# An attention and routed feed-forward kernel: the second K projected in the start, the engine orders of the start and of bodies 0 to 2 rewritten, constant matmuls at the beginning

## The chip, the cores and the metric

The kernel runs on one core of a Trainium2 chip. The metric is the device time of one execution in microseconds (us), as the median of the runs. The engines are TensorE (PE; its weight loads are PEld), VectorE (DVE), ScalarE (ACT), GpSimd (POOL) and SyncE (SP), which here only issues DMAs. Each has a queue of its own that it works off in order, and the queues meet through semaphores.

## The reference

There are 32 x 64 = 2048 tokens of 512 features. Cross-attention with 32 query heads and 8 K/V heads comes first, and then a small routed feed-forward part with a gate:

```python
q = rope(layernorm(x) @ Wq)              # 32 heads of 128
k = rope(ctx @ Wk); v = ctx @ Wv         # 8 heads of 128, four query heads share one
logits = 30 * tanh(q . k * 0.088 / 30)   # 64 x 64 for each batch and head
weights = softmax(where(mask, logits, -1e30))
x = x + (weights @ v) @ Wo
x = x + ffn(layernorm(x))                # routing to 8 of 128 slots, gate
```

## The kernel before

Every float32 operand of the large products is split in two float16 halves, a high one (a cast on ScalarE) and a low one (the rest, a subtraction on VectorE or GpSimd), and each product is made of three passes: high x high, high x low, low x high. A projection of one head over a group is so 4 feature chunks x 3 passes = 12 matmuls of 512 columns.

The tokens are cut in 4 groups of 512 (`NG = 4`), and the work in 32 bodies of one K/V head and one group each: body n makes the attention of its own pair, and on TensorE the projections of the next pair, m = n + 1, and the Wo product of the pair before, n - 1. Bodies 0 to 23 go head by head through the four groups. Body 0 has no Wo product yet. A start ahead of body 0 projects q, k and v of pair 0. Bodies 0 and 1 also carry the layernorm, transposes and splits of groups 2 and 3 (`ln = n + 2`).

The order of every engine is written by hand. On TensorE a body is: scores (`score`), then for each of four heads h a query projection (`project_q`), a Wo product (`project_o`), and for h < 2 the sums of the softmax (`sums`); at h = 3 the K projection (`project_k`); then `values` of the first half, `project_v`, `values` of the second half. In body 0 `project_v` stands ahead of both `values`. A query is rotated by three VectorE products out of PSUM (`rotate_products`) and a sum (`rotate_sum`), which GpSimd makes for the heads in `POOL_SUMS`; ScalarE casts it (`q_high`) and GpSimd subtracts (`q_low`). The next scores wait for the last low halves of q and k. K is rotated in the same buffer `rot_c`/`rot_s`, slot 0, as the even queries.

The softmax: ScalarE's tanh and exp, GpSimd's mask product (`mask_keys`), TensorE's sums, VectorE's reciprocal (`inverse_sum`), a DMA to DRAM and two back that spread it (`spread` on SP's queue), GpSimd's product (`probabilities`), and a cast and a low half (`p_high`, `p_low`).

The layernorm: VectorE's `tile_statistics` and `variance`, which ends with two operations of four columns (`veps`, `mneg`), GpSimd's power and shift (`inverse_root`), and the normalisation (`normalise` on ScalarE, for two tiles of group 0 on VectorE). The float32 result is transposed on TensorE into PSUM banks that it shares with `values` (`pv_ps`) and the Wo product (`out_ps`), and copied out and split by `xt_high` (ScalarE) and `xt_low` (VectorE). Until `xt_low` is through, those banks aren't free: this is the wait for xT in bodies 0 and 1. The context arrives transposed and is split by `ctx_high` and `ctx_low`.

Weights of a head are four chunks of 1280 columns. The first head's come in six pieces (`FIRST_W`), split in the start and, for the last two (part of Wo), in body 0. From body 1 on, a body splits one chunk at its end (`split_chunk_hi`, `split_w_lo`) out of the one buffer `w_raw`; bodies in `TWO_CHUNKS` split a second one in their middle. `late_chunk(n)` is the chunk that body n ends with. SP loads a chunk once the one before it is split.

## Time and profile before

| | |
|---|---|
| median of 3 runs | 1145.69 us (1145.56 to 1145.9) |
| the profiled execution | 1144.21 us, span 1142.4 us |
| TensorE busy | 1063.2 us, 93% of the span |
| TensorE weight loads | 553.1 us, 48%, beside the matmuls |
| VectorE, GpSimd, ScalarE busy | 868.8, 465.2, 386.3 us (76%, 41%, 34%) |
| mean granted clock of TensorE | 0.98 |
| bytes moved by DMA | 53.13 MB, 47 GB/s in the mean |

The rows and the text read the same execution: times are microseconds from the start of its span. In the timeline a row is one instruction, or several of one kind merged (x24), with its start and duration, the engine, the line of the kernel, output and inputs, and in brackets the engine's idle time before it with what ended it. The granted clock (PEclk) is the share of full speed, 2.4 GHz, that TensorE had in a stretch: 0.50 is its low level, 1.2 GHz.

### The profile page before, as it was taken

The numbers are of one execution on the slowest core, as the hardware profiler recorded it, in microseconds if no ns is written. First come the engines' busy times: TensorE is split into PE (matmuls) and PEld (weight loads), VectorE is DVE, ScalarE is ACT, GpSimd is POOL, SyncE is SP. The second block draws the span as 40 slices with busy tenths as digits, with TensorE's granted clock in tenths as the row PEclk, the third lists the DMA queues.
The fourth block names the chain that finished last, engine by engine and source line by source line (L and its number), as shares of the span: only waits on it lengthen the run. The fifth ranks groups of instructions, "written<-read, shape, count | busy, mean of one in ns | idle before, by whom it ended". The sixth has DMA issues, their size and how long they took to land.

```text
span 1142.4 us, 18350 instructions
## 1 busy us (share of the span) xinstructions
PE 1063.2 (93%) x7400; PEld 553.1 (48%) x7400; DVE 868.8 (76%) x1303; ACT 386.3 (34%) x665; POOL 465.2 (41%) x367
## 2 busy tenths in 40 slices
PE   5757999999999999999999999999999999998886
PEld 3343445555555445555555555554445544554443
DVE  5856778777877778778878878878768948758587
ACT  4353333333323233333333333333223232332324
POOL 1575344443344443333344444343433344243425
PEclk8888999999999999999999999999999999999998
DMA  9001111111111111111111111111120000000003
GB/s 376 22 20 42 51 57 42 43 43 42 29 34 42 43 42 43 43 42 43 41 35 43 42 34 43 43 42 56 43 68 20 11 11 19 19 1 20 19 1 147
DMA packets 45860, 53.13 MB, mean 47 GB/s; under 512 B 3792, under 2 KB 37200, under 8 KB 45136
## 3 DMA queue, kind: packets, MB, share of 16 engines
q1 hardware_dynamic: 44336, 49.65, 13.3%
q10 hardware_dynamic: 1440, 2.30, 0.6%
q8 instruction: 59, 0.97, 0.3%
q14 instruction: 25, 0.20, 0.1%
HBM read 47.48 MB, written 4.46 MB: 45 GB/s over the span
## 4 chain that ended last, share of the span: by engine, by line
PE 65%; DVE 20%; POOL 3%; issue 3%; ACT 3%; DMA 2%; SPq 0%; DVEq 0%; ACTq 0%
PE proj_ps L366 32%; PE out_ps L366 20%; DVE rot_s L1236 5%; PE pv_ps L436 4%; PE score_ps L414 3%; DVE rot_c L1233 2%; DVE attn L1199 2%; DVE rot_c L1241 2%; DMA rden<-rden_d 1%; PE score_ps L422 1%; PE pv_ps L366 1%; POOL qT L1087 1%; POOL e L1128 1%; DVE xn L1369 1%; DVE rden_c L1272 1%
## 5 line engine op out<-in xcount | busy, mean ns | idle before, releaser
L366 PE MATMUL proj_ps<-xT,w 128*128 128x512 f16 x1524 | 353.9, 382 | 4.3 <-DVE rot_s L1236 4.3
L366 PE MATMUL out_ps<-w,attn 128*128 128x512 f16 x1536 | 352.0, 379 | 0.2 <-DVE w L1199 0.2
L366 PEld LDWEIGHTS out_ps<-w,attn 128*128 128x128 f16 x1536 | 149.7, 98 | 182.8 <-issue 4.3
L366 PEld LDWEIGHTS proj_ps<-xT,w 128*128 128x128 f16 x1524 | 142.8, 99 | 183.6 <-issue 23.5
L1087 POOL TENSOR_TENSOR qT<-rot_c,qT 128x512 f16<-128x512 f32 x128 | 151.4, 1183 | 166.8 <-ACT qT L800 166.8
L1233 DVE TENSOR_TENSOR rot_c<-proj_ps,cos_q 128x512 f32<-128x512 f32 x128 | 87.6, 684 | 157.0 <-PE proj_ps L366 156.9
L1236 DVE TENSOR_TENSOR rot_s<-proj_ps,sin_q 64x512 f32<-64x512 f32 x256 | 176.1, 688 | 3.4
L1123 POOL TENSOR_TENSOR e<-e,mask 128x512 f32<-128x512 f32 x64 | 80.3, 1278 | 228.4 <-ACT e L919 228.4
L815 ACT CAST prob<-e 128x512 f16<-128x512 f32 x64 | 39.5, 618 | 364.5 <-POOL e L1128 364.5
L1128 POOL TENSOR_TENSOR e<-e,rden 128x512 f32<-128x512 f32 x64 | 82.5, 1288 | 189.9 <-DMA rden<-rden_d 189.9
L800 ACT CAST qT<-rot_c 128x512 f16<-128x512 f32 x128 | 78.8, 615 | 178.8 <-DVE rot_c L1241 164.4
L1241 DVE TENSOR_TENSOR rot_c<-rot_c,rot_s 128x512 f32<-128x512 f32 x153 | 134.0, 876 | 5.3
L366 PE MATMUL proj_ps<-w,cT 128*128 128x128 f16 x1536 | 94.9, 223 | 9.4 <-DVE xT L1228 9.4
L1199 DVE SCALAR_TENSOR_TENSOR attn<-pv_ps,attn 128x512 f16<-128x512 f32 x128 | 82.1, 683 | 23.0 <-ACT attn L821 22.4
L366 PEld LDWEIGHTS proj_ps<-w,cT 128*128 128x128 f16 x1536 | 89.5, 100 | 16.3 <-DVE xT L1228 9.9
L1290 DVE SCALAR_TENSOR_TENSOR x_res<-out_ps,x_res 128x512 f32<-128x512 f32 x128 | 87.4, 683 | 11.4 <-PE out_ps L366 11.1
L366 PE MATMUL proj_ps<-cT,w 128*128 128x512 f16 x372 | 85.4, 379 | 0.9 <-DVE rot_s L1236 0.8
L1132 POOL TENSOR_TENSOR prob<-e,prob 128x512 f16<-128x512 f32 x64 | 85.2, 1332 | 2.2 <-ACT prob L815 2.2
L821 ACT ACTIVATE attn<-pv_ps 128x512 f16<-128x512 f32 x128 | 69.2, 592 | 40.0 <-PE pv_ps L436 40.0
L436 PE MATMUL pv_ps<-prob,v 64*128 64x256 f16 x768 | 53.7, 273 | 15.0 <-DVE attn L1199 12.8
L1272 DVE RECIPROCAL rden_c<-score_ps 128x128 f32<-128x128 f32 x64 | 60.6, 947 | 0.6 <-PE score_ps L422 0.6
L366 PEld LDWEIGHTS proj_ps<-cT,w 128*128 128x128 f16 x372 | 36.1, 98 | 44.8 <-issue 1.8
(199 smaller groups left out, 887.0 us busy)
## 6 DMA issues: line engine op xcount, KB each, us to landing
w_raw<-weights_dram SPq DMA_DIRECT2D x28, 640.0 KB, 4.0
rden<-rden_d SPq DMA_DIRECT2D x128, 128.0 KB, 2.9
x_res<-x_dram SPq DMA_DIRECT2D x3, 1024.0 KB, 16.4
out_dram<-x_res SPq DMA_DIRECT2D x12, 256.0 KB, 2.0
w<-weights_dram SPq DMA_DIRECT2D x2, 640.0 KB, 11.4
cT<-ctx_t_dram SPq DMA_DIRECT2D x4, 256.0 KB, 5.0
x_res<-x_dram ACTq DMA_DIRECT2D x4, 256.0 KB, 5.2
cT<-ctx_t_dram SPq DMA_DIRECT2D x1, 1024.0 KB, 12.8
```

What stands on the lines that cost most here:

```text
L366: last = nc.tensor.matmul(out_ap, a, b, start=i == 0, stop=i == len(terms) - 1)
L436: last = nc.tensor.matmul(pv_ps[j][:, cols], v[rows, a, 2 * f + pp, :], prob[rows, b, f, cols], start=i == 0, stop=i == 2)
L800: nc.scalar.copy(qT[:, 0, h, :], rot_c[:, h % 2, :]).then_inc(q_hi, 1)
L1087: nc.gpsimd.tensor_tensor(qT[:, 1, h, :], rot_c[:, h % 2, :], qT[:, 0, h, :], ALU.subtract).then_inc(q_lo, 1)
L1123: nc.gpsimd.tensor_tensor(by_batch(e[:, f, :]), by_batch(e[:, f, :]), over_batches(mask01[:, :]), ALU.mult).then_inc(masked, 1)
L1128: nc.gpsimd.tensor_tensor(e[:, f, :], e[:, f, :], rden[:, f, :], ALU.mult).then_inc(probs, 1)
L1132: nc.gpsimd.tensor_tensor(prob[:, 1, f, :], e[:, f, :], prob[:, 0, f, :], ALU.subtract).then_inc(p_lo, 1)
L1199: return nc.vector.scalar_tensor_tensor(out=dst, in0=src, scalar=scale, in1=hi, op0=ALU.mult, op1=ALU.subtract)
L1233: nc.vector.tensor_tensor(by_batch(rot_c[:, slot, :]), by_batch(bank[:, :]), over_batches(cos), ALU.mult)
L1236: last = nc.vector.tensor_tensor(by_batch(rot_s[to, slot, :]), by_batch(bank[of, :]), over_batches(sin[of, :]), ALU.mult)
L1241: return nc.vector.tensor_tensor(rot_c[:, slot, :], rot_c[:, slot, :], rot_s[:, slot, :], ALU.add)
L1290: nc.vector.scalar_tensor_tensor(out=tile, in0=out_ps[p % 2][:, :], scalar=1.0 / (A_SCALE * W_SCALE), in1=tile, op0=ALU.mult, op1=ALU.add) ...
```

## The change

- TensorE begins with 30 constant float32 matmuls of 128 columns (`WARM_UP`). `project_k` of pair 1 moves from body 0 to the end of the start, behind the transposes of group 1. The K of pairs 0 and 1 is rotated in the buffer `rden` instead of `rot_c`/`rot_s` (`k_rot_pair`). In body 0 the transposes of group 2 stand behind the third query instead of the fourth, and `project_v` between the two `values`, as in the other bodies.
- VectorE: in the start all statistics of group 0 and its variance stand ahead of the weight splits, tiles 2 and 3 are normalised ahead of the third split, K's rotation stands behind two query rotations, and K's low half ahead of the fourth; the second K's rotation ends the start. The two small operations of each variance, the copy of the mask and the tables made of it go to GpSimd. In body 0 the split of the fifth first-weight piece comes over from GpSimd.
- GpSimd: `POOL_SUMS` loses (0, 3), (1, 3) and (2, 3) and gains (0, 2). The context split of group 1 is cut in halves; that of group 2 moves from the end of body 0 into body 1, behind its first `q_low`, and the last half of group 3's from the end of body 1 behind the mask products of body 2. In body 0 the first `probabilities` stand ahead of the second `q_low` instead of behind the third.
- ScalarE: its casts follow these orders; the high half of the context of group 2 is cast early in body 1, and the last split of first weights stands at the end of body 0.
- Weights: `TWO_CHUNKS` is (2, 10, 23) instead of (1, 2, 23). Body 1 splits chunk 4 alone, body 2 chunks 5 and 6, bodies 3 to 9 one each, and body 10 catches up with two. The second chunk's low half is made in two halves, at h = 1 and h = 2.

```diff
-POOL_SUMS = frozenset({(0, 1), (0, 3), (1, 1), (1, 3), (2, 1), (2, 3)})
+POOL_SUMS = frozenset({(0, 1), (0, 2), (1, 1), (2, 1)})
+WARM_UP = 30
...
+        def k_rot_pair(m):
+            return (rden[:, 0, :], rden[:, 1, :]) if m < 2 else rot(0)
...
-        TWO_CHUNKS = (1, 2, GROUP_MAJOR - 1)
+        TWO_CHUNKS = (2, 10, GROUP_MAJOR - 1)
         def late_chunk(n):
-            return {1: 5, 2: 7}.get(n, n + AHEAD + (n == GROUP_MAJOR - 1))
+            return n + CHUNKS - 1 + len([d for d in TWO_CHUNKS if d <= n])
...
                 if n == 1:
-                    sp.wait_ge(ctx_split, NG - 1)
+                    sp.wait_ge(ctx_split, NG)
                     sp.dma_start(c_raw[:, :], ctx_t[:, NG - 1, PART // 2:PART]).then_inc(c_in[NG - 1], 16)
...
             def project_q(m, parity, g, h):
                 if h == 0:
-                    wait(pe, k_read, m)
-                    if m == 1:
-                        pe.wait_ge(q_read, 3)
+                    if m == 2:
+                        pe.wait_ge(q_read, QPK + 3)
+                    elif m > 0:
+                        pe.wait_ge(k_read, max(m, 2))
...
             def project_k(m, parity, g):
-                pe.wait_ge(q_read, QPK * m + 3)
+                pe.wait_ge(q_read, QPK * m + 3 if m > 1 else 3)
...
+            pe.wait_ge(ones_ok, 1)
+            for _ in range(WARM_UP):
+                nc.tensor.matmul(proj_ps[0][:, 0:P], ones_m[:, :], ones_m[:, :], start=True, stop=True)
             first_k()
...
             transpose_x(1)
+            pe.wait_ge(ctx_split, 2)
+            project_k(1, 0, 1)
...
-                    if h == QPK - 1 and ln == 2:
+                    if h == 2 and ln == 2:
                         transpose_x(ln)
-                    if h == QPK - 1:
+                    if h == QPK - 1 and n > 0:
...
-                if n == 0:
-                    project_v(m, there, g)
                 values(n, 0)
...
-                if n > 0:
-                    project_v(m, there, g)
+                project_v(m, there, g)
                 values(n, 1)
...
-            normalise(0, (0, 1))
             split_first_hi(2)
+            normalise(0, (0, 1))
             split_first_hi(3)
             xt_high(0)
-            k_high(0)
             v_high(0)
-            ctx_high(1)
+            ctx_high(1, 0, PART // 2)
+            ctx_high(1, PART // 2, PART // 2, 1)
             q_high(0, 0)
             normalise(1, (0, 1))
             q_high(0, 1)
             normalise(1, (2, 3))
+            k_high(0)
+            xt_high(1, (0, 1))
             q_high(0, 2)
+            xt_high(1, (2, 3))
             q_high(0, 3)
-            xt_high(1)
...
+                if n == 0:
+                    k_high(1)
...
+                if ln == NG - 1:
+                    ctx_high(2)
+                if n == 2:
+                    ctx_high(NG - 1, PART // 2, PART // 2, 1)
...
+                nc.gpsimd.tensor_scalar(veps[:, :], mv[:, :, 1], LN_EPS, None, ALU.add).then_inc(ln_arg, 1)
+                nc.gpsimd.tensor_scalar(mneg[:, :], mv[:, :, 0], -1.0, None, ALU.mult).then_inc(ln_arg, 1)
...
             inverse_root(1)
             q_low(0, 0)
             rotated_q(0, 1)
+            rotate_sum(k_rot_pair(0), k_read, 1).then_inc(k_rot_pool, 1)
             q_low(0, 1)
+            rotated_q(0, 2)
             q_low(0, 2)
-            rotated_q(0, 3)
             q_low(0, 3)
...
+                if n == 2:
+                    ctx_low(NG - 1, PART // 2, PART // 2, 1)
...
                     if (m, h) in POOL_SUMS:
                         rotated_q(m, h)
+                    if h == 1 and n == 0:
+                        probabilities(n, 0)
                     q_low(m, h)
+                    if h == 0 and n == 1:
+                        ctx_low(2)
...
-            tile_statistics(0, 0)
-            tile_statistics(0, 1)
+            for p in range(TPG):
+                tile_statistics(0, p)
+            variance(0)
             split_first_lo(0)
             split_first_lo(1)
...
             split_first_lo(3)
+            xt_low(0)
+            v_low(0)
+            statistics(1)
+            dve.wait_ge(mask_ok, 5)
+            rotate_q(0, 0)
+            rotate_q(0, 1)
             dve.wait_ge(consts_in, 16)
             rotate_k(0)
...
+            rotate_q(0, 2)
             k_low(0)
-            dve.wait_ge(mask_ok, 4)
-            dve.wait_ge(k_lo, 1)
-            for h in range(QPK):
-                rotate_q(0, h)
+            rotate_q(0, 3)
             xt_low(1)
+            rotate_k(1)
...
                 if ln is not None:
                     statistics(ln)
+                if n == 0:
+                    k_low(1)
...
-                    if h == 1 and n in TWO_CHUNKS:
-                        split_w_lo(late_chunk(n) - 1, w_raw[:, :])
+                    if h in (1, 2) and n in TWO_CHUNKS:
+                        split_w_lo(late_chunk(n) - 1, w_raw[:, :], (h - 1) * W_CHUNK // 2, W_CHUNK // 2, done=h == 2)
```

## Rows read from the trace of the kernel before

**Rows 1.** Stages: length, busy PE, PEld, DVE, ACT, POOL; granted clock, DMA share, GB/s.

```profile
0.00:48.41 48.41, 27.18 (x143) 16.09 (x143) 31.08 (x59) 20.08 (x29) 17.90 (x19) 0.89 0.60 235
48.41:84.86 36.45, 24.91 (x188) 14.75 (x188) 23.96 (x40) 18.56 (x28) 23.06 (x17) 0.81 0.05 15
84.86:128.75 43.89, 33.63 (x238) 18.30 (x236) 28.12 (x46) 16.73 (x27) 20.11 (x16) 0.92 0.13 40
128.75:161.07 32.32, 30.32 (x223) 15.58 (x222) 25.86 (x35) 11.96 (x19) 15.65 (x11) 1.00 0.18 58
161.07:191.15 30.08, 30.08 (x223) 15.57 (x222) 24.14 (x34) 9.85 (x17) 12.29 (x10) 1.00 0.13 41
```

**Rows 2.** Timeline, TensorE: start, duration, line, output and inputs [idle before, releaser].

```profile
35.83 7.04 PE L366 MATMUL proj_ps<-xT,w 128*128 128x512 f16 x24 [4.31 <-DVE rot_s L1236]
...
48.41 1.76 PE L414 MATMUL score_ps<-qT,kT 128*64 128x256 f16 x24 [3.80 <-POOL qT L1087]
...
76.73 4.50 PE L366 MATMUL proj_ps<-w,cT 128*128 128x128 f16 x48 [9.42 <-DVE xT L1228]
...
111.34 1.94 PE L466 MATMUL pv_ps<-consts_sb,xn 128*128 128x128 f32 x8 [7.53 <-DVE xT L1228]
```

**Rows 3.** Timeline, VectorE and GpSimd in the start.

```profile
8.38 1.28 DVE L1205 BATCH_NORM_STATS2 bn<-x_res 128x6 f32<-128x512 f32 x2
...
19.19 1.00 DVE L1318 TENSOR_SCALAR xn<-x_res,mv,rstd 128x512 f32<-128x512 f32 x2
...
27.61 2.46 DVE L1205 BATCH_NORM_STATS2 bn<-x_res 128x6 f32<-128x512 f32 x4
...
28.83 4.06 POOL L1082 TENSOR_TENSOR cT<-cT 128x2048 f16<-128x2048 f32 x1 [4.44 <-ACT cT L777]
...
30.38 2.54 DVE L1214 TENSOR_SCALAR veps<-mv 128x4 f32<-128x4 f32 x1
...
34.55 0.20 POOL L1077 TENSOR_TENSOR shift_n<-mneg,rstd 128x4 f32<-128x4 f32 x1
```

**Rows 4.** Timeline, the first queries' rotation, cast and low half.

```profile
33.67 0.69 DVE L1233 TENSOR_TENSOR rot_c<-proj_ps,cos_q 128x512 f32<-128x512 f32 x1
34.38 1.39 DVE L1236 TENSOR_TENSOR rot_s<-proj_ps,sin_q 64x512 f32<-64x512 f32 x2
...
35.80 0.69 DVE L1241 TENSOR_TENSOR rot_c<-rot_c,rot_s 128x512 f32<-128x512 f32 x1
...
46.51 0.62 ACT L800 CAST qT<-rot_c 128x512 f16<-128x512 f32 x1 [2.72 <-POOL rot_c L1092]
...
47.20 1.15 POOL L1087 TENSOR_TENSOR qT<-rot_c,qT 128x512 f16<-128x512 f32 x1 [0.73 <-ACT qT L800]
```

**Rows 5.** Stages of 10 us (columns as in rows 1): granted clock and DMA share.

```profile
20.00:30.00 10.00, 10.00 (x74) 7.87 (x74) 9.13 (x19) 5.05 (x7) 2.43 (x2) 0.72 1.01 415
...
70.00:80.00 10.00, 3.27 (x31) 3.27 (x32) 5.15 (x8) 3.13 (x7) 6.75 (x5) 0.50 0.00 0
```

**Rows 6.** Timeline, TensorE: V of a later body, and float32 matmuls near the end.

```profile
123.22 2.85 PE L366 MATMUL proj_ps<-w,cT 128*128 128x128 f16 x48
...
1117.37 3.70 PE L366 MATMUL score_ps<-cT,xT 128*128 128x512 f32 x8
```

**Rows 7.** Timeline, bodies 0 and 1: the split of x, a reciprocal and its probabilities.

```profile
74.19 1.29 DVE L1228 TENSOR_TENSOR xT<-out_ps,xT 128x512 f16<-128x512 f32 x2 [8.45 <-ACT xT L784]
...
93.95 0.94 DVE L1272 RECIPROCAL rden_c<-score_ps 128x128 f32<-128x128 f32 x1
...
100.36 1.26 POOL L1128 TENSOR_TENSOR e<-e,rden 128x512 f32<-128x512 f32 x1 [5.04 <-DMA rden<-rden_d]
```

**Rows 8.** Timeline, VectorE: a sum beside GpSimd's mask operation.

```profile
135.12 1.46 DVE L1241 TENSOR_TENSOR rot_c<-rot_c,rot_s 128x512 f32<-128x512 f32 x1
```

**Rows 9.** Timeline, end of body 2: a weight split and the next query.

```profile
160.41 1.49 DVE L1199 SCALAR_TENSOR_TENSOR w<-w_raw,w 128x1280 f16<-128x1280 f32 x1 [0.25 <-ACT w L768]
...
162.50 2.76 PE L366 MATMUL proj_ps<-xT,w 128*128 128x512 f16 x12
```

More of the change, by code:

```diff
@@ L379, in project_q @@
                 if h == 0:
[L380 to L382 removed]
+                    if m == 2:
+                        pe.wait_ge(q_read, QPK + 3)
+                    elif m > 0:
+                        pe.wait_ge(k_read, max(m, 2))
                 elif h == 1:
[L384 removed]
+                    pe.wait_ge(v_lo, max(m, 1))
                     if m == 1:
@@ L770, in ctx_high @@
             def ctx_high(g, at=0, n=PART, half=0):
-                act.wait_ge(c_in[g], 16 * (half + 1))
+                act.wait_ge(c_in[g], 16 * (half + 1 if g == NG - 1 else 1))
                 if g == 2:
@@ L775, in ctx_high @@
                     act.wait_ge(c0_odd, KC // 2)
-                wait(act, ctx_split, g - 2 + half)
+                elif g == NG - 1:
+                    act.wait_ge(ctx_split, 2)
                 nc.scalar.copy(cT[:, 2 * PART * g + at:2 * PART * g + at + n],
-                               ctx_raw[g] if g < NG - 1 else c_raw[:, :]).then_inc(ctx_hi, 1)
+                               ctx_raw[g][:, at:at + n] if g < NG - 1 else c_raw[:, :]).then_inc(ctx_hi, 1)
             def xt_high(g, chunks=range(KC)):
@@ L803, in k_high @@
                 act.wait_ge(*k_rotated(m))
-                nc.scalar.copy(kT[:, 0, :], rot_c[:, 0, :]).then_inc(k_hi, 1)
+                wait(act, scores, 2 * m)
+                nc.scalar.copy(kT[:, 0, :], k_rot_pair(m)[0]).then_inc(k_hi, 1)
             def v_high(m):
@@ L975, in body @@
                     values_copy(second, pv_ps, (0, 1))
+                if ln == NG - 1:
+                    p_high(n, 1)
+                    xt_high(ln, (2, 3))
                 q_high(m, 3)
@@ L991, in body @@
                 if 1 <= n < GROUP_MAJOR:
+                    if n == 1:
+                        act.wait_ge(w0_split, 5)
+                        act.wait_ge(w0_split_o, 1)
                     split_chunk_hi(late_chunk(n))
@@ L1079, in ctx_low @@
             def ctx_low(g, at=0, n=PART, half=0):
+                src = ctx_raw[g][:, at:at + n] if g < NG - 1 else c_raw[:, :]
                 at += 2 * PART * g
-                pool.wait_ge(ctx_hi, g + half)
-                nc.gpsimd.tensor_tensor(cT[:, at + PART:at + PART + n], ctx_raw[g] if g < NG - 1 else c_raw[:, :],
+                pool.wait_ge(ctx_hi, g + half + (g > 1))
+                nc.gpsimd.tensor_tensor(cT[:, at + PART:at + PART + n], src,
                                         cT[:, at:at + n], ALU.subtract).then_inc(ctx_split, 1)
@@ L1159, in body @@
                         probabilities(n, h)
-                    if h == 1 and n == 0:
-                        split_first_lo(4, w0_split_o)
                     if h == 2 and n == 0:
-                        probabilities(n, 0)
-                    if h == 3 and n == 0:
                         p_low(n, 0)
                         probabilities(n, 1)
-                        p_low(n, 1)
                     if h == 2 and first is not None:
@@ L1207, in variance @@
             def variance(g):
-                base = (2 * TPG + 2) * g
+                base = 2 * TPG * g
+                wait(dve, ln_shift, g)
                 for p in range(TPG):
@@ L1279, in a_low, with split_w_lo @@
                 last.then_inc(a_lo, 1)
-            def split_w_lo(chunk, src, at=0, n=W_CHUNK, late=0):
+            def split_w_lo(chunk, src, at=0, n=W_CHUNK, late=0, done=True):
                 dve.wait_ge(w_hi, chunk - CHUNKS + 1 + late)
                 first = chunk % RING * W_CHUNK + at
-                minus(w[:, bass.ds(first + RING * W_CHUNK, n)], src[:, at:at + n], W_SCALE,
-                      w[:, bass.ds(first, n)]).then_inc(w_split, 1)
+                last = minus(w[:, bass.ds(first + RING * W_CHUNK, n)], src[:, at:at + n], W_SCALE,
+                             w[:, bass.ds(first, n)])
+                if done:
+                    last.then_inc(w_split, 1)
             def add_output(n, p):
@@ L1454, in body @@
                         if ln is not None:
-                            xt_low(ln, range(KC) if ln == 2 else (2, 3))
+                            xt_low(ln, (2, 3, 0, 1) if ln == 2 else (2, 3))
+                        if ln == 2:
+                            split_first_lo(4)
                         if first is not None:
```

140 lines of the change are left out of this document (66 added, 74 removed).

## The prediction, made before the result was known

> **What bounds the kernel now.** I read the stage view first, cut where the scores of a body begin: the start takes 48.41 us with TensorE busy for 27.18, body 0 36.45 with 24.91, body 1 43.89 with 33.63, body 2 32.32 with 30.32, and body 3 30.08 with 30.08 [rows 1]. So TensorE bounds the kernel from body 2 on, and nearly all that the change can win lies ahead of 161 us, where TensorE is idle for 21.2, 11.5, 10.3 and 2.0 us. Then the timeline of TensorE, for what it waits for there: in the start the first query's rotation (4.31 us) and the last low half of q ahead of the first scores (3.80), in body 0 the split of transposed x (9.42), in body 1 the same (7.53) [rows 2]. Each is a chain over VectorE, ScalarE and GpSimd, whose order the change rewrites. The clock is second: granted at 0.89, 0.81 and 0.92 of full speed over the first three stages [rows 1].
>
> **The change part by part.** I follow the new queues in their order with durations of this one execution. It took 1144.21 us with a span of 1142.4, and lies 1.48 below the median of the runs, 1145.69: gains are taken off 1144.21, and the 1.48 is added at the end.
>
> *Start, up to the first scores (now at 48.41).* VectorE does all four tiles' statistics ahead of the weight splits: from 8.4, four of 0.64 and their variances, so to 11.4 [rows 3]. GpSimd gets the mask copy and the two small operations of each variance. No row shows these on GpSimd; its product of the same four columns took 0.20 [rows 3], which I take for each; up to 1 each is the other end. They may also stand behind both splits, some 1.2 for their 1024 columns by the 1.49 of 1280 [rows 9]. The power and the shift so end between 13.6 and 15.0; I take 14. Tiles 2 and 3 are normalised at once (1.00), no longer behind a split as now, at 19.19 [rows 3], so the transposes end near 16.7. V (2.85 at the high clock level [rows 6]), its two copies (0.62 and 0.69), and the statistics of group 1 (2.46 and 0.3) put the first rotation at 24.3, where it is at 33.67 [rows 3, 4]. Of these 9.4 us, some 2.4 are the operation of four columns that took 2.54 while GpSimd's context split of 4.06 ran [rows 3].
>
> From there VectorE has no gap: four query rotations and one of K at 0.69 + 1.39 = 2.08 each, two sums and K's low half at 0.69, and about 1.3 of waits for ScalarE's K copy and for GpSimd. That is 10.4 + 2.1 + 1.3 = 13.8, so to 38.1; the last cast (0.62) and low half (1.15) [rows 4] put the scores at 39.7, hand-overs not counted, **8.7 earlier**. The second K, twelve products of the kind that took 2.76 [rows 9], runs while TensorE would wait for this chain and costs nothing; with that cover gone it would cost the 2.76.
>
> The warm-up is 30 float32 matmuls, each two instructions. Eight such with 512 columns took 3.70, so one of 128 takes about 0.11 at the high level, and twice that at the low [rows 6]: 6.6 to 13.2 us for the sixty. From about 1 us they end at 8 to 14; I take 10.5, between, since work that was back to back from 20 to 30 us had the clock at 0.72 in the mean [rows 5], so it rose within that stretch. The first K waits for its weight split at 12.1 anyway, so a warm-up that ends by then is hidden; one that ends at 14 delays it by 2. What it buys is V and the first query at the high level, 2 to 4 us of the 9.4; that is lost if the clock falls in the thin work between 11 and 16 us.
>
> *Body 0 (36.45 now).* Behind the scores VectorE still has the x split (4 x 0.645 [rows 7]), the second K's rotation (2.77), statistics (2.8) and that K's low half, which GpSimd's mask operations will hold (a sum of 0.69 lasted 1.46 beside them [rows 8]): 37.8 + 2.6 + 2.8 + 2.8 + 1.5 = 47.5 for the first rotation. Then rotation and sum 2.77, reciprocal 0.95, 5.47 from its end to the probabilities (93.95 + 0.94 to 100.36 [rows 7]), these 1.27 and 0.35 behind a sum, q's low half 1.15, which now stands behind them on GpSimd, the fourth rotation 2.77, the x split 2.58: it ends at 65.1, where TensorE's wait for it now ends at 76.73 [rows 2]. Values (0.85), V at the low level (4.50, as now after the long wait [rows 2]) and values follow: the second scores start at 71.2, now 84.86. V no longer stands ahead of the first values, which hides their copies. The last two first-weight pieces are split beside V; with that cover gone they would cost VectorE about 1. So **4.9 more**, of which 2.76 is the K that left the body.
>
> *Body 1 (43.89 now).* Up to TensorE's wait it keeps its shape: 111.34 - 7.53 - 84.86 = 18.95 [rows 1, 2], so to 90.2. The wait shrinks: the reciprocal ends at 81.0, probabilities begin at 86.5 (1.26), then GpSimd's sum (as long), a cast, q's low half, the cast of the third query (0.62), the copies of x (1.06) and their low halves (1.29 [rows 7]) end at 93, so the wait is about 2.8 instead of 7.53: the double weight chunk (1.49 on VectorE, about as much on ScalarE) and one GpSimd sum are out of the way. Transposes and a query, now after the long wait, gain 1.6 at the high level (the eight transposes took 1.94 [rows 2]), and 0.5 comes from shorter waits behind them. The context split of 4.06 [rows 3] moves into this body, on GpSimd between q's low half, to 81.2, and the probabilities at 86.5: hidden by 1.2 us; beyond that it costs what it overruns. Scores 2 start at 108.3, now 128.75: **6.8 more**.
>
> *Bodies 2 to 10.* Body 2 keeps a double chunk, now split in two halves, and gets half a context split, about 1 us on ScalarE and 2 on GpSimd, beside TensorE work: 0.5 gained. Body 10 gets the other double chunk. Body 2 costs 2.24 over body 3 [rows 1], so 0.5 to 2.2; I take **1.5 lost**, nearer to the one row there is. In bodies 3 to 9 a chunk is split one body before its use instead of two. Now the split begins at 160.41 and lasts 1.49, and the query begins at 162.50 [rows 9], a margin of 0.6: no cost. On SP the second half of the last context waits for one more split, and a weight load of body 2 for VectorE's later half; by the order of the queues both land some 2 us before their copies.
>
> Sum: 8.7 + 4.9 + 6.8 + 0.5 - 1.5 = **19.4**. 1144.2 - 19.4 = 1124.8, and with 1.48 it is **1126**.
>
> **A rule weighed.** Rows: VectorE's sum with both inputs in SBUF took 1.46 beside GpSimd's mask and 0.69 alone, and its four-column operation 2.54 [rows 3, 4, 8]; GpSimd's start beside two VectorE splits in a row is in no row, and 14 for the shift lies between its bounds. The Trainium skill (SBUF — State Buffer, "Who interferes with whom") has a VectorE operation with two SBUF inputs and a GpSimd one that reads SBUF shut each other out for the whole instruction, whoever starts first. By that rule, taken to its end, GpSimd's small operations would wait for both splits, normalisation would begin at 15.0, and the time would be 1127.
>
> **Rivals.**
> - *Clock.* The clock falls ahead of V, or the warm-up ends at 14: V and the first query come 2 to 4.5 us later, and VectorE with them. For it: the clock stood at its low level, 0.50, from 70 to 80 us, about the long wait [rows 5]. 1129 to 1131.
> - *No collisions.* K's low half, the sums near 37 and 90 us meet no GpSimd operation, and the shift ends at 13.6: 1.5 + 0.7 + 1.2 + 0.4 less, and hand-overs: 1121. Against it: GpSimd is busy for 23.06 of body 0's 36.45 [rows 1].
> - *Given back.* On GpSimd the probabilities now stand ahead of q's low half in body 0, and the context split ahead of the probabilities in body 1. If either overruns, TensorE's waits come back to half of what they were, (9.42 + 7.53) / 2 = 8.5: 1134.
> - *Nothing.* The start hangs on the loads, which fill the DMA engines up to 30 us (share 1.01 [rows 5]): 1145.7. Against it: no wait in rows 2 names a load.
> - *Slower.* The weights of bodies 3 to 9 come late: VectorE's split behind a late copy of ScalarE's makes each of seven query starts wait. It decides from 0.6 us late, and outweighs 19.4 once each body loses 2.8; with 3.3 each it is 1149. Against it: the margin in rows 9.
>
> **How the numbers follow.** Forecast (1120 to 1133) 0.60, clock 0.14, no collisions 0.10, given back 0.09, nothing 0.03, slower 0.04. The range 1117 to 1136 leaves out about 0.15: the last two, part of "given back" and the tails; it takes in the unknown GpSimd prices, up to 4 us at the start. A difference under 0.2% can't be told from none. Faster 0.93, same 0.03, slower 0.04.
>
> **What would show it.** Right: scores of bodies 0 to 3 begin near 39.7, 71, 108 and 140; VectorE's four-column operations are gone; TensorE's wait ahead of the values of body 0 is about 7.5 us, that in body 1 about 2.8; body 10 is 1 to 2 us longer than body 9. Wrong: a first rotation after 27 us (clock or GpSimd), the scores of bodies 1 and 2 over 40 us apart, or waits for a weight split at the query starts of bodies 3 to 9.

## The result, and the profile after

| | before | after |
|---|---|---|
| median of the runs | 1145.8 us (1145.56 to 1146.91) | 1132.83 us (1128.64 to 1135.41) |
| ratio, 95% interval | | 0.9881 (0.985 to 0.9912) |
| profiled execution, its span | 1144.21, 1142.4 us | 1133.34, 1131.5 us |
| TensorE busy | 1063.2 us | 1071.6 us |

The change made the kernel 1.2% faster. 13.0 of the 19.4 us of the forecast's sum were gained; the time is 6.8 above the 1126 that had been forecast, and inside the range. First the page of the changed kernel, its line of busy times (us, share of the span, instructions):

```profile
PE 1071.6 (95%) x7460; PEld 559.6 (49%) x7460; DVE 869.0 (77%) x1297; ACT 385.9 (34%) x665; POOL 464.1 (41%) x378
```

TensorE is busy 8.4 us longer, as the warm-up alone adds 8.90. What was saved is mostly waits. The stages, cut where the scores begin, answer to [rows 1] and have its columns; behind body 3 stand body 10, body 27 (body 29 is the same) and all from the last scores on:

```profile
0.00:39.65 39.65, 31.93 (x215) 21.95 (x216) 29.77 (x53) 20.95 (x31) 22.16 (x29) 1.00 0.73 287
39.65:71.10 31.45, 23.22 (x176) 14.58 (x176) 24.31 (x38) 15.19 (x24) 17.90 (x16) 0.79 0.06 18
71.10:107.18 36.08, 32.19 (x238) 17.37 (x236) 26.77 (x44) 17.56 (x27) 21.18 (x17) 1.00 0.06 16
107.18:141.32 34.14, 30.31 (x222) 15.55 (x220) 26.98 (x36) 11.95 (x19) 14.58 (x11) 1.00 0.23 70
141.32:173.03 31.71, 31.71 (x223) 16.34 (x221) 24.20 (x34) 9.97 (x17) 12.29 (x10) 0.95 0.13 39
...
354.33:386.16 31.83, 30.16 (x223) 15.61 (x222) 25.53 (x36) 11.02 (x18) 12.49 (x10) 1.00 0.19 58
876.54:923.75 47.21, 44.28 (x272) 22.19 (x270) 30.27 (x51) 13.63 (x25) 17.49 (x12) 0.96 0.04 13
...
1046.91:1131.50 84.59, 66.43 (x304) 32.65 (x302) 58.02 (x123) 30.38 (x55) 32.77 (x21) 0.90 0.16 56
```

The same view of the kernel before, for the two late stages:

```profile
893.81:939.13 45.32, 42.59 (x273) 21.82 (x271) 30.07 (x51) 13.61 (x25) 17.48 (x12) 1.00 0.04 13
...
1060.50:1142.40 81.90, 64.42 (x304) 32.12 (x302) 58.63 (x123) 30.39 (x55) 32.79 (x21) 0.93 0.16 58
```

The start is 8.76 us shorter, body 0 5.00 and body 1 7.81. Other stages are longer than in the execution of the kernel before: body 2 by 1.82, body 3 by 1.63, body 10 by 1.75, bodies 27 and 29 by 1.9 each, and the last stage by 2.69. In body 3, body 27 and the last stage TensorE does the same work in more busy time at a lower granted clock (0.95 for 1.00, 0.96 for 1.00, 0.90 for 0.93).

The timeline of TensorE after, answering to [rows 2] (columns as there):

```profile
1.04 8.90 PE L525 MATMUL proj_ps<-ones_m 128*128 128x128 f32 x60 [1.04 <-DVE ones_m L1330]
11.01 1.04 PE L486 MATMUL score_ps<-cT,w 128*128 128x512 f16 x4 [1.08 <-ACT w L781]
...
17.42 2.84 PE L374 MATMUL proj_ps<-w,cT 128*128 128x128 f16 x48
...
63.99 1.46 PE L445 MATMUL pv_ps<-prob,v 64*128 64x256 f16 x12 [7.92 <-DVE xT L1259]
65.39 5.03 PE L374 MATMUL proj_ps<-w,cT 128*128 128x128 f16 x48
...
92.32 1.16 PE L475 MATMUL pv_ps<-consts_sb,xn 128*128 128x128 f32 x8 [2.27 <-DVE xT L1259]
...
140.56 0.83 PE L445 MATMUL pv_ps<-prob,v 64*128 64x256 f16 x12 [2.34 <-DVE attn L1233]
```

The wait of body 0 is 7.92 us (about 7.5 forecast), that of body 1 2.27 (2.8 forecast). V behind the long wait takes 5.03, at the low level; V in the start takes 2.84, at the high one. The wait of 2.34 at the end of body 2 is longer than the one that stood there before, 1.23 (shown below); the forecast had no such growth.

VectorE and GpSimd in the start, answering to [rows 3, 4]:

```profile
12.20 0.55 POOL L1095 TENSOR_SCALAR veps<-mv 128x4 f32<-128x4 f32 x1
...
14.25 0.20 POOL L1100 TENSOR_TENSOR shift_n<-mneg,rstd 128x4 f32<-128x4 f32 x1
...
16.77 0.96 DVE L1233 SCALAR_TENSOR_TENSOR w<-w 128x768 f16<-128x768 f32 x1
16.89 1.02 POOL L1137 TENSOR_TENSOR cos_q<-consts_sb,keep 128x64 f32<-128x64 f32 x1 [2.44 <-DVE keep L1353]
...
24.20 0.66 DVE L1264 TENSOR_TENSOR rot_c<-proj_ps,cos_q 128x512 f32<-128x512 f32 x1
```

The shift ends at 14.45 (14 taken), and the first rotation begins at 24.20 (24.3). The three operations that moved to GpSimd ahead of the shift took 0.63, 0.55 and 0.23 us, within the 0.20 to 1 of the forecast. The first table product took 1.02 beside a weight split of VectorE's (16.77 to 17.73); the next, of the same shape and with no such split beside it, took 0.31. Body 2, at its beginning and in its second half, and in a second fence the second half in the kernel before:

```profile
112.90 2.14 POOL L1106 TENSOR_TENSOR cT<-c_raw,cT 128x1024 f16<-128x1024 f32 x1
113.55 2.04 DVE L1272 TENSOR_TENSOR rot_c<-rot_c,rot_s 128x512 f32<-128x512 f32 x1
...
126.35 0.82 DVE L1233 SCALAR_TENSOR_TENSOR w<-w_raw,w 128x640 f16<-128x640 f32 x1 [5.00 <-ACT w L781]
...
130.43 1.29 DVE L1233 SCALAR_TENSOR_TENSOR w<-w_raw,w 128x640 f16<-128x640 f32 x1
...
135.03 0.68 DVE L1264 TENSOR_TENSOR rot_c<-proj_ps,consts_sb 128x512 f32<-128x512 f32 x1
```

```profile
154.78 0.68 DVE L1233 TENSOR_TENSOR rot_c<-proj_ps,consts_sb 128x512 f32<-128x512 f32 x1
...
160.31 0.83 PE L436 MATMUL pv_ps<-prob,v 64*128 64x256 f16 x12 [1.23 <-DVE attn L1199]
```

A sum that takes 0.69 alone [rows 4], and took 1.46 in this very place in the kernel before [rows 8], now takes 2.04 and ends 0.55 behind GpSimd's context split (112.90 to 115.04). The two halves of the weight chunk take 0.82 and 1.29, where the kernel before made one split of 1.49. K's rotation (the lines at 135.03 and 154.78) so begins 27.85 us into the body, where it was 26.03; from there to the next scores both kernels take 6.29. So VectorE's queue ahead of K makes the whole 1.82: 0.58 is the sum, 0.62 the halves, and 0.79 a longer way of the first reciprocals over the DMA (6.18 from their end to the probabilities, for 5.39), with 0.17 made good in between.

### The profile page after: what moved, and what is told of

Read it like the earlier page. It is cut to its first block, busy times and chain, and to the rows that moved or that the text cites. A ratio compares the mean times of both kernels' runs of the same rounds, so it can differ in the third digit from the quotient of the medians.

```text
span 1131.5 us, 18506 instructions
## 1 busy us (share of the span) xinstructions
PE 1071.6 (95%) x7460; PEld 559.6 (49%) x7460; DVE 869.0 (77%) x1297; ACT 385.9 (34%) x665; POOL 464.1 (41%) x378
## 4 chain that ended last, share of the span: by engine, by line
PE 67%; DVE 19%; issue 4%; DMA 3%; ACT 3%; POOL 3%; SPq 0%; ACTq 0%; DVEq 0%
PE proj_ps L374 33%; PE out_ps L374 21%; DVE rot_s L1267 5%; PE pv_ps L445 4%; PE score_ps L423 3%; DVE rot_c L1264 2%; DVE rot_c L1272 2%; PE pv_ps L374 2%; DVE attn L1233 2%; DMA rden<-rden_d 2%; PE score_ps L431 1%; DMA rden_d<-rden_c 1%; DVE rden_c L1306 1%; DVE xn L1398 1%; POOL e L1162 1%
## 5 line engine op out<-in xcount | busy, mean ns | idle before, releaser
L1111 POOL TENSOR_TENSOR qT<-rot_c,qT 128x512 f16<-128x512 f32 x128 | 148.5, 1161 | 169.8 <-ACT qT L814 169.8
L1157 POOL TENSOR_TENSOR e<-e,mask 128x512 f32<-128x512 f32 x64 | 80.7, 1285 | 239.8 <-ACT e L938 239.8
L1272 DVE TENSOR_TENSOR rot_c<-rot_c,rot_s 128x512 f32<-128x512 f32 x154 | 136.3, 885 | 5.3
L1326 DVE SCALAR_TENSOR_TENSOR x_res<-out_ps,x_res 128x512 f32<-128x512 f32 x128 | 87.4, 683 | 11.2 <-PE out_ps L374 10.9
L1233 DVE SCALAR_TENSOR_TENSOR w<-w_raw,w 128x1280 f16<-128x1280 f32 (+3 forms) x32 | 44.3, 1385 | 19.3 <-ACT w L781 19.3
```

The lines of the kernel that those rows point to most:

```text
L1111: nc.gpsimd.tensor_tensor(qT[:, 1, h, :], rot_c[:, h % 2, :], qT[:, 0, h, :], ALU.subtract).then_inc(q_lo, 1)
L1157: nc.gpsimd.tensor_tensor(by_batch(e[:, f, :]), by_batch(e[:, f, :]), over_batches(mask01[:, :]), ALU.mult).then_inc(masked, 1)
L1233: return nc.vector.scalar_tensor_tensor(out=dst, in0=src, scalar=scale, in1=hi, op0=ALU.mult, op1=ALU.subtract)
L1272: return nc.vector.tensor_tensor(pair[0], pair[0], pair[1], ALU.add)
L1326: nc.vector.scalar_tensor_tensor(out=tile, in0=out_ps[p % 2][:, :], scalar=1.0 / (A_SCALE * W_SCALE), in1=tile, op0=ALU.mult, op1=ALU.add) ...
```

## The experiments

In each, TensorE's constant matmuls (two instructions each) are float32 on a matrix of ones, and their results are used by nothing. Ratios are against runs of the kernel before on the same chip.

**The changed kernel again,** unaltered, to see what differs between its executions.

> The changed kernel once more, unaltered. Theory: its times are spread (1128.6 to 1135.4 in four) because short waits of TensorE behind body 2, of 1.5 to 4.5 us, make its clock fall in some executions and not in others. Then time and mean granted clock go together, about 1.1 us for each 0.001 of the mean, and the median is 1130 to 1134. Rival: the spread has another cause (DMA), and time and mean clock are not related.

1130.57 us (1127.98 to 1132.59), ratio 0.9871 (0.9853 to 0.989). Stages of the profiled execution (columns as above; body 0, body 1, body 2, body 3):

```profile
39.52:69.94 30.42, 22.07 (x176) 13.24 (x177) 24.33 (x38) 15.31 (x24) 17.97 (x16) 0.83 0.06 18
69.94:107.66 37.72, 33.79 (x239) 18.08 (x237) 26.82 (x44) 17.50 (x27) 21.19 (x17) 0.95 0.05 15
107.66:141.30 33.64, 30.31 (x223) 15.56 (x221) 26.97 (x36) 11.95 (x19) 14.58 (x11) 1.00 0.23 71
141.30:171.38 30.08, 30.08 (x223) 15.57 (x221) 24.30 (x34) 9.86 (x17) 12.30 (x10) 1.00 0.13 41
```

Here body 1 has the lower clock (0.95) and is 1.64 longer than above, and body 3 has 1.00 and is 1.63 shorter. Body 2 is long in both executions, at a clock of 1.00. So body 2's loss belongs to the engines, and body 3's to the clock of one execution. Time and mean granted clock go together in both series of four, as the theory had it (here from 0.986 at 1127.98 to 0.979 at 1132.59), with some 0.7 us for each 0.001 in this series in place of 1.1.

**Without the warm-up.**

```diff
-WARM_UP = 30
+WARM_UP = 0
```

> The changed kernel without the 30 constant matmuls. Theory (warm-up worth 2 to 4 us): the clock is at its low level in the first V and the first query, V takes 4.5 to 4.8 instead of 2.84, the first scores start at 41.5 to 43.5 instead of 39.65, and what is late there stays late: second scores at 73 to 75. Rival (the warm-up is hidden behind VectorE's chain and buys nothing): first scores within 0.5 us of 39.65.

1129.59 us (1125.43 to 1130.52), ratio 0.9857 (0.9837 to 0.9878): as fast as with it. TensorE in the start:

```profile
10.95 1.86 PE L486 MATMUL score_ps<-cT,w 128*128 128x512 f16 x4 [10.95 <-ACT w L781]
...
14.31 1.42 PE L493 MATMUL score_ps<-cT,w 128*128 128x512 f16 x4
...
17.48 2.84 PE L374 MATMUL proj_ps<-w,cT 128*128 128x128 f16 x48
```

The first K begins at the low level (1.86 for four products, 1.04 with the warm-up), and brings the clock up itself: V takes the same 2.84 and begins 0.06 later, and so do the first scores (39.71). So with the new order the warm-up buys nothing: no long wait stands between the first K and V any more.

**The warm-up alone,** in the kernel before.

```diff
+            pe.wait_ge(ones_ok, 1)
+            for _ in range(30):
+                nc.tensor.matmul(proj_ps[0][:, 0:P], ones_m[:, :], ones_m[:, :], start=True, stop=True)
             first_k()
```

> The kernel before with the 30 constant matmuls at its beginning and nothing else. Theory (the matmuls buy nothing by themselves: TensorE waits 2.5 us for the late normalisation and the clock falls again, or it has risen by itself during the first K): first scores within 1 us of 48.41, time within 0.2% of before. Rival (the high clock carries through V and the first query): V takes 2.85 instead of 4.79, first scores at 45 to 46.5, 2 to 3 us off the whole.

1150.54 us (1148.71 to 1153.3), ratio 1.0047 (1.003 to 1.0063): slower. TensorE in the start, and in a second fence bodies 1 and 2 as stages:

```profile
10.70 1.03 PE L477 MATMUL score_ps<-cT,w 128*128 128x512 f16 x4
...
19.74 0.69 PE L453 MATMUL out_ps<-consts_sb,xn 128*128 128x128 f32 x2 [2.49 <-DVE xn L1321]
...
21.51 4.09 PE L366 MATMUL proj_ps<-w,cT 128*128 128x128 f16 x48
```

```profile
83.54:129.56 46.02, 34.70 (x238) 18.61 (x237) 28.12 (x46) 16.73 (x27) 20.27 (x16) 0.89 0.13 38
129.56:163.30 33.74, 31.93 (x222) 16.31 (x220) 25.08 (x35) 11.96 (x19) 15.64 (x11) 0.95 0.18 55
```

The first K runs at the high level, but the wait of 2.49 us for the normalisation of the third tile follows, and V still takes 4.09 (4.79 before). The first scores come 1.1 earlier (47.30). Bodies 1 and 2 then take 2.1 and 1.4 more than before [rows 1] with a lower clock (0.89 for 0.92, 0.95 for 1.00). But a kernel that differs from the kernel before in body 0 alone (the last but one run below) had 45.48 and 33.11 us there, at 0.87 and 0.95, so these falls aren't shown to come from the warm-up. Neither the theory (within 0.2%) nor its rival had the loss, and its cause is open.

**The half context split of body 2 later** on GpSimd, behind the first low half.

```diff
-                if n == 2:
-                    ctx_low(NG - 1, PART // 2, PART // 2, 1)
                 first = carries(n, FFN_FIRST)
...
+                    if h == 0 and n == 2:
+                        ctx_low(NG - 1, PART // 2, PART // 2, 1)
```

> The changed kernel with GpSimd's last half context split of body 2 moved from behind the mask products to behind the first low half of q, where GpSimd waits 5.8 us for the spread reciprocals. Theory (that split holds VectorE's first rotation sum of body 2, 2.04 us instead of 0.69, and with it the reciprocal, the probabilities and the double weight chunk): the sum takes 0.7, body 2 takes 32 to 33 instead of 34.14, TensorE's wait ahead of its second values is 1 to 1.7 instead of 2.34, and body 3 falls to 30.1 if the clock no longer drops ahead of it: 1.5 to 3.5 us less in all. Rival (the two halves of the weight chunk alone make body 2 long): body 2 stays within 0.5 of 34.

1129.59 us (1127.79 to 1132.76), ratio 0.9867 (0.9847 to 0.9887), not told apart from the changed kernel by the total. VectorE's sum, and TensorE's wait at the end of body 2:

```profile
114.88 0.69 DVE L1272 TENSOR_TENSOR rot_c<-rot_c,rot_s 128x512 f32<-128x512 f32 x1
...
140.19 1.20 PE L445 MATMUL pv_ps<-prob,v 64*128 64x256 f16 x12 [2.28 <-DVE attn L1233]
```

The sum is back at 0.69, K's rotation begins 26.14 us into the body, and body 2 takes 32.79 (108.52 to 141.31), 0.85 to 1.35 less. TensorE's wait ahead of K's projection (1.49 and 0.99 in the two executions of the changed kernel) is gone. The one of 2.28 at the end stays, where the theory had 1 to 1.7, with the clock at its low level behind it (the scores take 2.76 for 1.50), and body 3 takes 31.39. So the context split was the larger part of body 2's loss; the wait at its end does not come from it.

**The small operations of the variance back** on VectorE.

```diff
-                nc.gpsimd.tensor_scalar(veps[:, :], mv[:, :, 1], LN_EPS, None, ALU.add).then_inc(ln_arg, 1)
-                nc.gpsimd.tensor_scalar(mneg[:, :], mv[:, :, 0], -1.0, None, ALU.mult).then_inc(ln_arg, 1)
...
+                nc.vector.tensor_scalar(veps[:, :], mv[:, :, 1], LN_EPS, None, ALU.add).then_inc(ln_arg, 1)
+                nc.vector.tensor_scalar(mneg[:, :], mv[:, :, 0], -1.0, None, ALU.mult).then_inc(ln_arg, 1)
```

> The changed kernel with the two four-column operations of each layernorm variance back on VectorE. Theory (there they wait for whatever GpSimd runs): the one of group 1 waits for a half of the context split, up to 2.1 us, the one of group 2 for the mask products, 0.5 to 1.5; first scores at 40.5 to 42 instead of 39.6, second at 71.5 to 74 instead of 70 to 71. Rival (waits for GpSimd shift the order but not the chain): first scores within 0.4 us of 39.6 and second within 0.6.

1131.57 us (1129.9 to 1140.36), ratio 0.9893 (0.9849 to 0.9937), not told apart from the changed kernel by the total. VectorE ahead of the first rotation:

```profile
23.95 1.84 DVE L1246 TENSOR_SCALAR veps<-mv 128x4 f32<-128x4 f32 x1
...
25.77 0.68 DVE L1265 TENSOR_TENSOR rot_c<-proj_ps,cos_q 128x512 f32<-128x512 f32 x1
```

Four columns take 1.84 beside GpSimd's context split again (2.54 before, when the split was in one piece), and the first rotation begins 1.57 later (25.77 for 24.20). The scores follow at 41.23 and 72.79, 1.6 to 2.9 later than in the two executions of the changed kernel. This part of the start's gain is shown.

**The double weight chunk back in body 1,** `TWO_CHUNKS` as before, with ScalarE's waits moved to the earlier chunk.

```diff
-        TWO_CHUNKS = (2, 10, GROUP_MAJOR - 1)
+        TWO_CHUNKS = (1, 2, GROUP_MAJOR - 1)
...
```

> The changed kernel with the double weight chunks in bodies 1, 2 and 23 again instead of 2, 10 and 23. Theory (the forecast: the chunk is a part of body 1's wait): TensorE's wait in body 1 grows from 2.3 by 1.3 to 3 us, third scores start at 108.5 to 110.5 instead of 107.4, body 10 shrinks from 31.9 to 30.1, so the sum is within 1 us. Rival (the chunk is hidden in body 1's chain): third scores stay within 0.5 us of 107.4, and with body 10 the kernel gains 1.8.

1131.97 us (1131.23 to 1134.03), ratio 0.9887 (0.986 to 0.9914). TensorE's wait in body 1, and the stage:

```profile
94.48 1.94 PE L475 MATMUL pv_ps<-consts_sb,xn 128*128 128x128 f32 x8 [5.68 <-DVE xT L1259]
```

```profile
69.85:111.12 41.27, 33.96 (x238) 18.44 (x236) 28.50 (x46) 18.73 (x28) 21.84 (x17) 0.92 0.09 30
```

The wait goes from 2.3 to 5.68, and body 1 from 37.72, in the execution whose clock fell there too, to 41.27; body 10 falls from 31.91 to 30.08. So moving the chunk gains some 3.5 in body 1, more than the 1.3 to 3 of the theory, and gives 1.8 back in body 10; the total does not tell the two kernels apart.

**The second K back in body 0,** with its rotation, cast and low half there.

```diff
             transpose_x(1)
-            pe.wait_ge(ctx_split, 2)
-            project_k(1, 0, 1)
...
-                    if h == QPK - 1 and n > 0:
+                    if h == QPK - 1:
...
```

> The changed kernel with the second K projected, rotated and split in body 0 again, in rot_c and rot_s, and no longer in the start. Theory (the forecast: 2.76 of body 0's gain is this K): first scores unchanged near 39.6, second scores 2 to 3.5 us later, 72.5 to 74.5. Rival (TensorE waits 7.9 us in body 0 for the split of x, so its K is hidden there, and VectorE's work only moves from ahead of that split to behind it): the x split ends 1.5 to 2.8 us sooner, and second scores start between 69 and 71.5, no later than now.

1130.14 us (1129.82 to 1132.46), ratio 0.9869 (0.9846 to 0.9892): the same total. TensorE in body 0:

```profile
56.98 2.75 PE L374 MATMUL proj_ps<-cT,w 128*128 128x512 f16 x12
64.74 1.46 PE L444 MATMUL pv_ps<-prob,v 64*128 64x256 f16 x12 [5.00 <-DVE xT L1253]
```

The K fills 2.75 of a wait that is 7.92 without it; the values begin 0.75 to 0.9 later all the same. Without the K in the start TensorE waits 6.03 ahead of the first scores (3.46 with it) and the first query behind them takes 4.25 at the low level (2.90 and 3.56); and VectorE's work on this K now stands behind the split of x, so that a wait of 1.33 for the attention's low half precedes the last values. Body 0 takes 32.86 for 30.42 and 31.45, so the second scores begin at 72.61, which is in the theory's range; body 3 begins at 142.25, where the changed kernel had 141.30 and 141.32. So some 0.9 us is left by then, and none in the total.

**Constant matmuls in five of TensorE's waits:** ahead of the first values of body 0, in bodies 27 and 29, in the last body, and in the last stage ahead of the query projection and the slot values.

```diff
+            def keep_busy(bank, count):
+                for _ in range(count):
+                    nc.tensor.matmul(bank[:, P:2 * P], ones_m[:, :], ones_m[:, :], start=True, stop=True)
...
+                if n == 0:
+                    pe.wait_ge(q_read, QPK + 3)
+                    keep_busy(proj_ps[0], 32)
                 if ln is not None:
                     pe.wait_ge(xt_lo, KC * (ln + 1))
                 values(n, 0)
...
```

> The changed kernel with constant matmuls in five more waits of TensorE, each batch shorter than its wait: 32 ahead of the first values of body 0 (wait 7.9 us), 8 ahead of the query projection of bodies 27 and 29 (2.0 each), 8 ahead of the first transposes behind body 31's first sums (2.3), 18 ahead of the last query projection (4.5), 12 ahead of the last slot values of group 2 (3.2). Theory (the clock falls in these waits): V of body 0 takes 2.85 instead of 5.03 and the second scores start 2 to 2.8 us sooner; the last 85 us shrink by 3 to 6; the mean granted clock is 0.99 or more, the spread of the times under 3 us, the median 1122 to 1127. Rival (the low stretches lie beside waits for other engines, so the clock costs nothing): the scores of body 1 and the end move by less than 1 us, or the batches delay the work.

1120.62 us (1119.03 to 1125.1), ratio 0.9789 (0.9765 to 0.9812), faster than both kernels. Stages, body 27 and the last:

```profile
875.62:920.99 45.37, 44.37 (x288) 23.76 (x286) 30.12 (x51) 13.61 (x25) 17.49 (x12) 1.00 0.04 13
...
1042.29:1123.00 80.71, 69.86 (x380) 39.40 (x378) 57.64 (x123) 30.38 (x55) 32.81 (x21) 0.97 0.16 59
```

Bodies 27 and 29 are back at 45.4 and 45.3 us with a clock of 1.00, and the last stage is 3.5 to 3.9 shorter than in the two executions of the changed kernel (84.20 and 84.59). The theory also had the times within 3 us of each other; they were 6 apart.

**Body 0's filling alone, and the four later ones alone.**

> The changed kernel with only the first of the five fillings: 32 constant matmuls ahead of the first values of body 0. Theory (each filling pays by itself, where it stands): V of body 0 takes 2.85 us instead of 4.0 to 5.0 and the scores of body 1 begin at 67.3 instead of 69.9 to 71.1; nothing else moves, so 1127 to 1128.5 us, where the changed kernel had 1130.6 and all five fillings 1120.6. Rival (one filling early on keeps the clock up in the later bodies as well): 1120 to 1123, with bodies 27 and 29 at 45.3 us in every execution.

> The changed kernel with the four later fillings (bodies 27 and 29, the last body, the last query projection, the last values) and none in body 0. Theory: scores of body 1 at 70 to 71 as without fillings, bodies 27 and 29 at 45.3 us, 1122.5 to 1125 us, so that the four are worth 6 to 8 us. Rival (the late stages were short in the undisturbed executions anyway, and the gain came from body 0): 1127 to 1129.

The first: 1123.09 us (1121.24 to 1126.13), ratio 0.979 (0.9763 to 0.9817). The later four: 1124.71 us (1123.66 to 1125.61), ratio 0.9804 (0.9787 to 0.9821). TensorE in body 0 with the first, and its body 29 as a stage:

```profile
55.74 7.31 PE L459 MATMUL proj_ps<-ones_m 128*128 128x128 f32 x64
...
63.74 2.85 PE L374 MATMUL proj_ps<-w,cT 128*128 128x128 f16 x48
```

```profile
953.25:1000.52 47.27, 44.28 (x272) 22.20 (x271) 30.32 (x51) 13.64 (x25) 17.48 (x12) 0.96 0.04 12
```

V is back at 2.85, and the scores of body 1 begin at 67.29. The total of the first lies just above the rival's range and well below the theory's, but body 29 is still 47.27, so the rival's reason isn't there. (Body 27 took 45.27, but it took 45.58 without any filling in the changed kernel's second execution.) Its trace is 4.3 us ahead of that second execution at body 3 (137.04 for 141.30) and 4.0 at the end; the medians say 7.5. That execution was the fastest of its series, 2.6 below its median; which stages the slower ones lose, no trace shows. So that a filling acts where it stands is seen in body 0 and fits the traces, and the whole gain of the first is not accounted for. The four later ones came out in the theory's range (45.9 and 45.3 us for bodies 27 and 29), though the last stage took 82.25 for the 80.71 of all five. Against the changed kernel's 0.9871 the one gained 0.8 points and the four 0.7, both together also 0.8: they don't add up, and that stays open.

**A filling in the kernel before,** 42 constant matmuls in its longest wait.

```diff
...
+                if n == 0:
+                    pe.wait_ge(rden_ok, 2)
+                    keep_busy(score_ps[0], 42)
                 if ln is not None:
                     pe.wait_ge(xt_lo, KC * (ln + 1))
```

> The kernel before, with 42 constant matmuls in TensorE's longest wait, of 9.42 us ahead of V in body 0, and nothing else. Theory (the order of the engines is what holds body 0 there, the clock only lengthens V): V from 4.50 to 2.85 us, but the values behind it still wait for the attention's low half (2.11 us now), so the scores of body 1 begin at 83.2 to 84.9 instead of 84.86, and the whole is 1143 to 1145.5 us. Rival (the low clock was a cause of its own in bodies 0 and 1, as the changed kernel's gain includes it): scores of body 1 at 82 or earlier and of body 2 at 125 or earlier, 1140 us or less.

1147.54 us (1145.22 to 1152.21) beside 1147.25 of the kernel before, ratio 1.0013 (0.9997 to 1.0029). TensorE at the end of body 0:

```profile
67.61 9.54 PE L450 MATMUL score_ps<-ones_m 128*128 128x128 f32 x84
77.22 2.85 PE L366 MATMUL proj_ps<-w,cT 128*128 128x128 f16 x48
...
84.31 1.46 PE L436 MATMUL pv_ps<-prob,v 64*128 64x256 f16 x12 [3.47 <-DVE attn L1206]
```

V is 1.65 shorter (4.50 before [rows 2]), and the wait behind it 1.36 longer (2.11 before): the attention's low half comes when it comes. The scores of body 1 begin at 85.70, later than either expectation, as the clock falls in that wait and the last values take 1.46 for 0.83. So the low clock of V was not what held body 0 of the kernel before, and filling its wait gains nothing.

**All together:** the five fillings, the later context split, no warm-up, and three more fillings.

```diff
...
+            pe.wait_ge(q_read, QPK)
+            keep_busy(proj_ps[1], 14)
...
+                            keep_busy(proj_ps[1], 10)
                         transpose_last_x((0, 1) if h == 1 else (2, 3))
...
+                if n in TWO_CHUNKS:
+                    pe.wait_ge(k_read, m + 1)
+                    keep_busy(proj_ps[0], 9)
                 values(n, 1)
...
```

> The changed kernel without the warm-up, with all five fillings, GpSimd's last half context split behind the first low half of body 2, and three more fillings: 14 constant matmuls ahead of the first scores, 10 ahead of the second transposes of body 1, 9 ahead of the last values of bodies 2, 10 and 23. Theory (the falls of the clock behind TensorE's waits of 2 to 4 us are what is left, and each costs 1.2 to 1.7 us): 1115 to 1118.5 us, granted clock 0.99 or more, scores of body 2 at 104 to 105.5. Rival (what is left are the waits themselves): 1119.5 to 1122, as with the five fillings.

1121.31 us (1120.33 to 1122.5), ratio 0.9775 (0.9758 to 0.9792); the granted clock of the profiled execution is 0.997. TensorE ahead of the first scores:

```profile
36.71 3.39 PE L459 MATMUL proj_ps<-ones_m 128*128 128x128 f32 x28
40.15 1.50 PE L423 MATMUL score_ps<-qT,kT 128*64 128x256 f16 x24
```

The time is in the rival's range: with the clock nearly full it is that of the five fillings. The 14 matmuls overran their wait, so the first scores came 0.4 to 0.6 late (40.15 for 39.71 without the warm-up and 39.52 with it). Body 2 took 32.15 with TensorE busy throughout (32.79 with the later context split and no filling), but body 10, also filled, took 32.14 where it had been 31.8 to 32.0 unfilled: there the wait itself sets the length, and the filling only occupies it.

## Why the prediction was right and where it was wrong

Gains by stage in us, the forecast beside the two profiled executions of the changed kernel, each against [rows 1] and the span of 1142.4:

| stage | forecast | after | after, again |
|---|---|---|---|
| start | 8.7 | 8.76 | 8.89 |
| body 0 | 4.9 | 5.00 | 6.03 |
| body 1 | 6.8 | 7.81 | 6.17 |
| body 2 | 0.5 | -1.82 | -1.32 |
| body 3 | 0 | -1.63 | 0.00 |
| body 10 | -1.5 | -1.75 | -1.83 |
| all others | 0 | -5.5 | -1.7 |
| sum | 19.4 | 10.9 | 16.2 |

- **The start** came out at its numbers: first rotation at 24.20, scores at 39.65 and 39.52 (39.7 forecast). In part that is luck. The terms as written add up to 23.6 for the rotation, and V began at 17.42, where the transposes were to end near 16.7; the two make up for each other. The last step adds to 39.9 and not 39.7. That taking the four-column operation off VectorE is worth 1.6 of these 9.4 is shown by putting it back (1.57 late); the other reorderings of the start were not tried one by one.
- **The warm-up was mis-sized.** "What it buys is V and the first query at the high level, 2 to 4 us of the 9.4" failed: without it V is 2.84 just the same, and the total no longer. The rise belongs to the order of the engines, so the start's sum was right with a term under the wrong name.
- **Body 0** came out as said, with luck and not for the reason given. VectorE's split of x ended at 63.93 and not 65.1 (K's low half, for one, took 0.66 where 1.5 was taken), and the values and V behind it took 1.46 and 5.03 at the low level where 0.85 and 4.50 were taken; the two cancel. In the second execution V took 4.00, and the body gained 6.03. "2.76 is the K that left the body" named the wrong engine: with the K back, its 2.75 on TensorE fill the wait (5.00 for 7.92), and what makes the body 1.4 to 2.4 longer is a slower first query, behind a longer wait in the start, and VectorE's work on this K. By the scores of body 3 it is 0.9, and in the total nothing.
- **Body 1** held: 7.81 and 6.17 around the 6.8. The double chunk put back lengthens its wait to 5.68. The context split that moved in cost nothing that shows: it ended at 85.02, ahead of the probabilities at 87.20. What the other GpSimd order did was not tried alone.
- **Body 2 failed.** "Beside TensorE work: 0.5 gained" became 1.3 to 1.8 lost. What moved in was not hidden beside TensorE's work but delayed VectorE's queue ahead of K's rotation; K's cast stands ahead of the attention's copies on ScalarE (137.87 and 138.40), and these end the body. GpSimd's context split holds VectorE's sum (2.04, with 1.46 before and 0.69 when the split is moved; 0.85 to 1.35 of the body), and the chunk in two halves takes 0.62 more. I had read that exclusion off [rows 8], a row of this very body, for body 0, and not asked it of body 2. The Trainium skill (SBUF — State Buffer, "Who interferes with whom") has a VectorE operation with two SBUF inputs and a GpSimd one that reads SBUF shut each other out until the one that holds is done; the trace agrees, with the sum done 0.55 behind the end of the split and in 0.69 without it. In the start its extreme reading, normalisation at 15.0, did not come: it began at 14.21.
- **Body 10** held, 1.75 and 1.83 lost for 1.5; of bodies 3 to 9, whose weight splits come a body later, most took the 30.08 of the kernel before. Body 6 took 30.73 and 30.94, but also 30.67 with the chunk put back.
- **The clock behind body 1 was in no term.** Bodies 3, 27 and 29 and the last stage each took 1.6 to 2.7 more in the first execution, at a lower granted clock, with the work unchanged. The rival "clock" named the start alone. But this is not shown to be the change's doing. Body 27 took 45.58 in the second execution, and the kernel before, with the warm-up alone and with its one filling, took 47.66 and 47.64 for body 29 and 84.45 and 83.99 for the last stage. The one execution that the forecast was worked from had none of these falls. The fillings bring bodies 27 and 29 to 45.3 to 45.9 us and the last stage to 80.7, or 82.25 with the later four alone. The Trainium skill (TensorE: Matmul & The Clock Gate, "HAM oscillation — how this bites in real kernels") describes a kernel whose matmuls start slow again after each long wait for data; the trace agrees for the wait of body 0 (V 5.03, and 2.85 with the wait filled).

## What to carry to other kernels

Follow each engine's queue through the new order: that forecast the start and two bodies within 1.2 us, though in part because errors cancelled. Ask of each operation that is moved on GpSimd which VectorE operation it will meet there, also in the bodies where it looks hidden. A stage that is longer in one execution may be longer without the change too; look at it in a second one. Matmuls at the very beginning bought nothing here; constant matmuls in the waits of the changed kernel took 0.8% off it, and in a wait of the kernel before, where another chain sets the end, nothing.

## What the runs showed of the hardware that was not expected

- The 30 constant matmuls at the beginning made the kernel before slower, 1.0047 (1.003 to 1.0063). The reason is open.
- Waits of nearly the same length end in either clock: body 1's second transposes, behind waits of 2.27 and 2.31 us, took 1.16 us in one execution of the changed kernel and 1.62 in the other. The two traces, 5.3 us apart, differ by the clock in body 0 (V 5.03 and 4.00), body 1, body 3 and body 27, not all in the same direction.
- The exclusion between VectorE and GpSimd holds both ways: GpSimd's product of 128 x 64 took 1.02 us beside a weight split of VectorE's and ended 0.18 behind it; the next one, on the same shape, took 0.31.
